# Gates transposed in one 128-row product, biases in 512-column products

## The diff under test

The gates of all 16 tiles (16 x 8 = 128 columns) are transposed by one product in place of four, so that row 8t + e of `gatesT` holds the gate of expert e for tile t. The bias operand grows from 32 x 512 to 128 x 2,048, block-diagonal over all 16 tiles, and each block takes one product of 512 columns in place of four of 128. Its load is moved behind that of w2. The table's operand is widened with zeros from 3 to 128 columns; VectorE still reads three rows.

```diff
-    parts.append(table.astype(np.float32))
+    table = np.zeros((D, D), dtype=np.float32)
+    table[:, 0:3] = np.stack([...], axis=1) - np.array(nowhere)
+    parts.append(table)
...
-        gatesT = sb("gatesT", [4 * E, NBLK * P])
+        gatesT = sb("gatesT", [P, P])
...
-        table_ps = banks[0:3, 6, P:P + NI]
+        table_ps = banks[:, 6, P:P + NI]
...
-        gatesT_ps = banks[0:4 * E, 5, :]
+        gatesT_ps = banks[:, 5, 0:P]
...
+            sp.dma_start(w2_all[:], w2).then_inc(w2_in, 16)
             sp.dma_start(b2_f[:], b2_blocks).then_inc(b2_in, 16)
-            sp.dma_start(w2_all[:], w2).then_inc(w2_in, 16)
...
-                nc.vector.tensor_scalar(table[:], table_ps, nowhere, None, ALU.add).then_inc(table_done, 1)
+                nc.vector.tensor_scalar(table[:], table_ps[0:3, :], nowhere, None, ALU.add).then_inc(table_done, 1)
...
-                for k in range(NBLK):
-                    last = nc.tensor.transpose(gatesT_ps[:, k * P:(k + 1) * P],
-                                               gates[:, blk_tiles(k), :].rearrange("p t e -> p (t e)"), ident_t[:])
-                last.then_inc(gatesT_done, 1)
+                nc.tensor.transpose(gatesT_ps, gates[:].rearrange("p t e -> p (t e)"), ident_t[:]
+                                    ).then_inc(gatesT_done, 1)
...
-                for j in range(4):
-                    nc.tensor.matmul(wo_ps[k][:, j * P:(j + 1) * P], gatesT[:, k * P:(k + 1) * P],
-                                     b2_f[:, j * P:(j + 1) * P], start=(j == 0), stop=False)
+                nc.tensor.matmul(wo_ps[k], gatesT[:], b2_f[:, blk_cols(k)], start=True, stop=False)
...
-    b2_blocks = np.zeros((4, E, 4, D), dtype=np.float32)
-    for t in range(4):
+    b2_blocks = np.zeros((T, E, T, D), dtype=np.float32)
+    for t in range(T):
         b2_blocks[t, :, t] = np.asarray(L0_ffn_b2)
...
-        "b2_blocks": b2_blocks.reshape(4 * E, 4 * D),
+        "b2_blocks": b2_blocks.reshape(T * E, T * D),
```

More of the change, by code:

```diff
@@ L69, in shape_constants @@
     nowhere = [0, (T - 1) * P, (T - 1) * row + D + 1 + E]
-    table = np.stack([expert_of * wrow, tile_of * P, tile_of * row + D + 1 + expert_of], axis=1) - np.array(nowhere)
-    parts.append(table.astype(np.float32))
+    table = np.zeros((D, D), dtype=np.float32)
+    table[:, 0:3] = np.stack([expert_of * wrow, tile_of * P, tile_of * row + D + 1 + expert_of], axis=1) - np.array(nowhere)
+    parts.append(table)
     last = np.zeros((D, 1), dtype=np.float32)
@@ L189, in linear_attention_with_pair_sorted_experts @@
         acc = sb("acc", [P, T * D])
-        at = np.cumsum([0, P, NV, NP, E, T, NP, 1, 1, NI, 3, 1]).tolist()
+        at = np.cumsum([0, P, NV, NP, E, T, NP, 1, 1, NI, P, 1]).tolist()
         before = cst[:, at[0]:at[1]]
```

## The program it belongs to

```python
xn = layernorm(x)
Q, K, V = xn @ Wq, xn @ Wk, xn @ Wv
Qf, Kf = elu(Q) + 1, elu(K) + 1                 # per head
att = (Qf @ (Kf.T @ V)) / (Qf @ sum(Kf) + 1e-6) @ Wo
probs = softmax(xn @ gate_w.T + gate_b)
vals, idx = top_k(probs, 2)
expert_out[e] = relu(xn @ w1[e] + b1[e]) @ w2[e] + b2[e]
out = x + att + sum(vals * expert_out[idx])
```

## Where the time went without the edit

| what | value |
|---|---|
| time, median of 3 runs | 113.93 us |
| runs | 113.93, 113.03, 114.43 us |
| span of the profiled execution (its own time is not listed apart) | 113.1 us |
| PE busy | 98.2 us (87%) |
| ACT busy | 61.7 us (55%) |
| DVE busy | 55.8 us (49%) |
| POOL busy | 50.5 us (45%) |
| mean granted TensorE clock | 0.990 |

### One profiled run, no edit

One profiled execution on the slowest core, in us unless ns is written; L12 is line 12 of the kernel. 1 busy time (PEld: TensorE's weight loads), 2 busy tenths in 40 slices (PEclk: granted clock), 3 DMA queues, 4 the chain that ended last, 5 costly groups with the idle time before them and its releaser, 6 DMA issues.

```text
span 113.1 us, 2881 instructions
## 1 busy us (share of the span) xinstructions
PE 98.2 (87%) x770; PEld 89.8 (79%) x770; DVE 55.8 (49%) x222; ACT 61.7 (55%) x175; POOL 50.5 (45%) x61
## 2 busy tenths in 40 slices
PE   6948796999998999789969999999799999999600
PEld 6937675697777889579958999999799999999500
DVE  0898589799979932303423333334333333433400
ACT  4369796733662121156735676776467767666200
POOL 5026402577777684110005005051423558787870
PEclk9999999999999999999999999999999999999996
DMA  3996000012111147888873646658747787994522
GB/s 95 298 319 245 9 6 0 0 66 62 50 53 50 54 123 231 214 231 269 261 217 103 127 136 163 169 148 172 148 121 163 159 174 165 198 168 66 46 23 23
DMA packets 16704, 15.06 MB, mean 133 GB/s; under 512 B 1937, under 2 KB 16273, under 8 KB 16561
## 3 DMA queue, kind: packets, MB, share of 16 engines
q1 hardware_dynamic: 13584, 12.50, 37.9%
q0 software_dynamic: 2816, 2.18, 13.7%
q10 hardware_dynamic: 288, 0.20, 0.6%
HBM read 11.64 MB, written 3.23 MB: 131 GB/s over the span
## 4 chain that ended last, share of the span: by engine, by line
PE 61%; DMA 11%; DVE 8%; ACT 6%; issue 4%; SPq 3%; POOLq 2%; POOL 1%; DVEq 0%
PE banks L1062 19%; PE banks L1075 18%; DMA w_now<-in_w1b 9%; PE banks L980 4%; PE banks L1031 4%; PE banks L1026 4%; PE banks L1001 3%; ACT xrow L508 2%; DMA x_tok<-in_x 2%; PE banks L913 2%; PE banks L1012 2%; POOLq L115 2%; PE banks L925 2%; PE banks L958 2%; POOL out L471 1%
## 5 line engine op out<-in xcount | busy, mean ns | idle before, releaser
L556 ACT ACTIVATE h<-banks,w_now 128x128 f32<-128x128 f32 x118 | 36.8, 364 | 20.4 <-PE banks L1062 20.1
L471 POOL DMA_INDIRECT out<-acc,token x16 | 25.0, 1562 | 33.5 <-DVE acc L803 32.3
L803 DVE SCALAR_TENSOR_TENSOR acc<-banks,xs,acc 128x128 f32 x59 | 20.7, 351 | 37.9 <-PE banks L1075 37.4
L1062 PE MATMUL banks<-xsT,w_now 128*128 x236 | 36.5, 278 | 1.9 <-DMA w_now<-in_w1b 1.7
L1075 PE MATMUL banks<-w_all,h 128*128 x236 | 36.0, 277 | 0.2 <-DVE acc L803 0.2
L1062 PEld LDWEIGHTS banks<-xsT,w_now 128*128 128x128 f32 x236 | 31.0, 192 | 2.8 <-issue 2.7
L1075 PEld LDWEIGHTS banks<-w_all,h 128*128 128x128 f32 x236 | 30.9, 192 | 0.6 <-issue 0.5
L455 POOL DMA_INDIRECT sorted_dram<-xrow,slot x16 | 16.2, 1011 | 5.4 <-issue 4.3
L540 ACT COPY attT<-banks 128x512 f32<-128x512 f32 x4 | 2.3, 585 | 7.2 <-PE banks L1012 7.2
L913 PE MATMUL banks<-wkvg_f,xT 128*128 128x136 f32 x32 | 4.8, 289 | 1.6 <-ACT xT L514 1.5
L980 PEld LDWEIGHTS banks<-vext,kf 128*128 128x128 f32 x32 | 4.1, 190 | 2.7 <-DVE kf L755 2.7
(11 more groups left out here) (99 smaller groups left out, 107.8 us busy)
## 6 DMA issues: line engine op xcount, KB each, us to landing
w_now<-in_w1b SPq DMA_DIRECT2D x59, 129.0 KB, 2.8
w_all<-in_w SPq DMA_DIRECT2D x1, 1032.0 KB, 7.0
out<-res SPq DMA_DIRECT2D x4, 256.0 KB, 3.3
xs<-sorted_dram SPq DMA_DIRECT2D x3, 276.0 KB, 4.5
x_tok<-in_x SPq DMA_DIRECT2D x3, 256.0 KB, 4.4
xs<-sorted_dram SPq DMA_DIRECT2D x2, 138.0 KB, 2.4
x_tok<-in_x SPq DMA_DIRECT2D x2, 128.0 KB, 2.4
sorted_dram<-xrow,slot POOLq DMA_INDIRECT x16, 2.4
```

The source lines that it names most:

```text
L471: nc.gpsimd.indirect_dma_start(out=out_rows, out_offset=bass.IndirectOffsetOnAxis(ap=token[:, s:s + 1], axis=0), in_=acc[:, s * D:(s + 1) ...
L556: nc.scalar.activation(h[:, i % NH, c, :], h_ps[i % NHP][:, c * P:(c + 1) * P], ACT.Relu, bias=w1_now[:, i % NW, H + c:H + c + 1]).then_in ...
L803: nc.vector.scalar_tensor_tensor(out=mine, in0=y_ps[i % NYP], scalar=xs[:, bass.ds(goff, 1)], in1=mine, op0=ALU.mult, op1=ALU.add).then_in ...
L1062: last = nc.tensor.matmul(h_ps[i % NHP][:, c * P:(c + 1) * P], w1_now[:, i % NW, c * P:(c + 1) * P], xsT[:, bass.ds(toff, P)], start=True, ...
```

## Forecast, written ahead of the run

The sorted rows, waiting on the scatter, were taken to bound what follows TensorE's projection, so about 1.2 us of saved work would become waiting and nothing reach the end: 113.7 us, range 112.6 to 114.8 us.

## Measured

Change in run time: +2.6%.

| | before | after |
|---|---|---|
| time, median | 114.18 us (113.03 to 114.65, 4 runs) | 117.10 us (116.97 to 117.40, 4 runs) |
| ratio, 95% interval | | 1.026 (1.021 to 1.031) |
| span of the profiled execution | 113.1 us | 115.3 us (its own time 117.11 us) |
| TensorE instructions called MATMUL | 770 | 743 |
| mean granted TensorE clock, profiled execution | 0.990 | 0.975 |

The change made the kernel slower by 2.6%. Measured again, in the last experiment, the ratio was 1.013 (1.005 to 1.021). Executions of one and the same kernel spread by up to 5% on the two chips of the experiments; the ratios leave the slow executions out, and the traces of three experiments (the loads and the table alone, the gap filled, the code fetch moved) are of such slow ones.

A forecast was written before the change was run, and what follows sets the result against it.

The forecast's parts named there:

- The sum of TensorE's work, 1.2 us less: TensorE, 32 to 46 us: transposes save 0.33 us, four blocks' bias products 0.88 us, in sum about 1.2 us.
- This work does not set what follows, because the sorted rows do: After the output projection (46.49 us) TensorE waited 0.34 us for sorted rows, which depend on the scatter, not on TensorE.
- So the saving only turns into waiting, and the rows come when they came before: Ahead of 46.8 us: faster projection gives about 1.2 us more waiting; at most hundredths or a few tenths reach the end.
- The added load is in ahead of the first scatter: The 1.05 MB bias operand, behind w2, should land by about 16 us, before the first scatter at 21 us.
- The strongest way to slower, that the load holds up the scatter, 117.2 us: Extra load, 3.3 us at 319 GB/s, delays what the scatter depends on, all reaching the end; slower by over 2%: 0.05.

The follow-up runs named there:

- the last experiment: The unmodified change and the change with 27 one-column products plus seven gap products, rerun on another chip: 115.92 us (ratio 1.013) and 113.92 us (ratio 1.000).
- the loads and the table alone: Kernel before, plus only the change's wide bias operand load behind w2 and 128-column table; four transposes and 128-column products stay: 115.01 us beside 114.97 us before.
- the gap filled: Changed kernel plus seven unused float32 128 x 128 products between the last projection and the first sorted rows: 117.39 us beside 114.97 us before.
- the code fetch moved: Changed kernel plus 27 one-column bf16 products in idle TensorE stretches ahead of 22 us, as many matmuls as the change removed: median 116.06 us.
- both edits: Changed kernel plus the 27 one-column products and the seven unused gap products: 114.95 us, ratio to before 1.007; again on another chip 113.92 us, ratio 1.000.

## Afterwards

### Why the prediction was wrong

The forecast was no change that matters, 113.7 us within 112.6 to 114.8 us. The kernel took 117.1 us, slower by 2.6% (2.1 to 3.1%), and by 1.3% (0.5 to 2.1%) when measured again later.

The cause: the change took 54 instructions, 27 matmuls with their weight loads, out of TensorE's stream. A 16 KB load of TensorE's code, which had come at 38.65 us, ahead of the first six loads of expert weights, now came at 41.17 us among them. One of SyncE's issues then took 1.40 us in place of 0.33 us. The loads of the sorted rows went out 0.34 us later, but of the 0.79 MB of weights ahead of them 0.51 MB had been moved by then, in place of 0.62 MB, and they landed up to 1.47 us later. TensorE, done with its projection earlier, stood idle until then, and in the profiled execution its granted clock fell to 0.50, from 2.4 to 1.2 GHz, as the visits (each a sorted tile's pass through one expert) began (49 to 51 us). Nothing made this up later: from the second visit to the last it took 55.80 us, and 55.81 us before.

Point by point:

- *The sum of TensorE's work, 1.2 us less.* The direction was right, the size too small. The bias products took 0.86 us a block, as forecast from the product with wq. But the projection's own eight instructions behind them fell too, from 1.09 to 0.89 us, a term that the sum did not have. A block took 1.75 us in place of 2.17 us, so that four save 1.68 us rather than 0.88 us. What made them shorter no run shows. The one transpose of the gates held TensorE for 0.22 us in place of 0.43 us, so that it saved 0.21 us and not the 0.33 us of the sum.
- *This work does not set what follows, because the sorted rows do.* This held: with the code fetch moved and the gap filled, and the shorter projection still in it, the kernel took 113.92 us, ratio 1.000 (0.995 to 1.005), and the stretch from the last scatter of token rows to the second visit's activation took 8.61 and 8.84 us in two executions, as before (8.83 us). The shorter projection brought nothing there.
- *So the saving only turns into waiting, and the rows come when they came before.* This is the step that failed. It took the landing of the rows as a thing that TensorE's stream could not touch, and idle time of TensorE as free. The stretch from the last scatter to the second visit's activation shows what each was worth; it took 8.83 us before and 10.62 us after. With matmuls of one column put back into idle stretches, as many as the change had taken out, the fetch came at 36.49 us, the long issue was gone, and the stretch took 9.62 us, with the clock still low. With the idle stretch filled by unused products, and the fetch left where it was, the clock stayed full and it took 9.53 us; in another execution of the unmodified change, whose clock stayed full by itself, 9.43 us. With both edits it took 8.61 and 8.84 us. So the fetch among the weight loads cost 0.6 to 1.0 us and the low clock 0.8 to 1.2 us, against 1.79 us for the two together; each figure is from one or two executions.
- *The added load is in ahead of the first scatter.* This held. The bias operand landed at about 15.8 us, 10.2 us after its issue, and the kernel before with the loads and the wide table alone had its sorted rows at 46.77 and 47.17 us, as before (46.79 and 47.17 us).
- *The strongest way to slower, that the load holds up the scatter, 117.2 us.* The time came out there, but not by this mechanism: the last scatter began 0.18 us later, less than executions of one program differ: in three whose instructions are the same up to there, the first scatter began at 21.27, 21.51 and 21.74 us (21.09 us before). That the time met this figure is chance.

The low clock is not in every execution. In another execution of the unmodified change TensorE was idle for 2.68 us at the same place and the clock stayed full; the ratio of that measurement was the smaller one. In the four executions of the first measurement the mean clock was 0.956 to 0.975, in the six of the second 0.970 to 0.992. With the idle stretch filled by unused products the clock was full there in three traces of three; with the stretch left idle, in one of three. The Trainium skill, page "TensorE: Matmul & The Clock Gate", section "Part 1: The HAM clock gate (the "warmup" mystery)", says that the gate follows recent activity and is not aligned to a kernel's start, so that one kernel switches at different points from run to run. The traces agree: granted 0.57 against 1.00 from 48 to 52 us in two executions of one kernel.

Of the fetch, the Trainium skill, page "Runtime: NRT & Kernel Launch", section "Instruction fetch mechanics", says that a sequencer loads its stream in blocks of 16 KiB through a DMA queue of its own while it executes, and that this is mostly hidden. The size agrees with the trace's packets. TensorE's projection went on without a gap at 41.17 us, but another engine's queue paid, as the issue of 1.40 us shows.

Left open: how a packet of code holds up SyncE's issue was not shown, only that the long issue came with the fetch in three of three executions and was absent in the five without it there. How the late weights hold up the rows' landing is read from the bytes moved, and no run changed it alone. The rows' landing does not settle everything either: with both edits the second group still landed 0.25 and 0.48 us later than before, counted from the last scatter, and the stretch to the second visit was as short as before. How much of the gap between 2.6% and 1.3% is the clock stays open, as there are no traces of the other executions. Their mean clocks do not sort the times: in the second measurement the three executions at 0.989 to 0.992 took 115.39 to 116.18 us, the three at 0.970 to 0.974 115.22 to 116.74 us. And the visits behind the second took 54.13 to 56.26 us in the eight traces, about as wide a range as the whole effect; part of the equal times of before and both edits may lie there.

### What to carry to other kernels

Work taken off an engine that is waiting for another is worth nothing, and can cost: ask what its longer idle time does to the clock of the next stretch, and leave it something to do if the clock matters there. In a long unrolled stream a removed instruction also moves every later load of code; when a latency-critical group of DMA issues becomes slower for no reason of its own, look for an instruction packet in the queues of that stretch. A difference of 1 to 2% between two such kernels may be where the fetches fall and not what was edited, and one trace of each is too few to tell.

### What the runs showed of the hardware

- A 16 KB packet of code lasted 0.88 to 1.83 us. Beside one, the issue of a weight load, 0.33 us as a rule, took up to 1.72 us, and that of a store of 256 KB, 0.43 us as a rule, 2.22 us (at 55.3 us, with the code fetch of 41.2 us moved to 36.5 us). Each of the eight traces has at least one issue of over 0.56 us beside such a packet: shifting the stream moved the collision and did not remove it.
- TensorE's clock fell to half after idle stretches of 2.40 and 0.91 us, and after one of 2.12 us, and stayed full over one of 2.68 us. Idle time of this length makes the fall possible, and not certain.
- Two fp32 instructions of 512 columns took 0.86 us against 1.08 us for eight of 128, and the eight of the next product 0.89 against 1.09 us when they followed the wide one.
